# An LSTM kernel: one step's f32 input projection moved from ahead of step 0 into step 0's slot, in place of zero products

**Profile.** How to read it: one execution, slowest core, us unless ns; L and a number is a source line. 1 busy time by engine, 2 the same in 40 slices (tenths; PEclk the granted TensorE clock), 3 DMA queues, 4 the chain that set the end, 5 groups by cost and what they waited for, 6 DMA issues and landing times.

```text
span 697.9 us, 30543 instructions
## 1 busy us (share of the span) xinstructions
PE 690.0 (99%) x12391; PEld 327.8 (47%) x12391; DVE 502.6 (72%) x1863; ACT 327.9 (47%) x867; POOL 13.7 (2%) x40
## 2 busy tenths in 40 slices
PE   8999999999999999999999999999999999999997
PEld 2333444444444444444444444444444444444445
DVE  3889777777677777777777776777767777777665
ACT  4877444444443443544444444444444344354442
POOL 0010000000000000000000000000000000000000
PEclk9999999999999999999999999999999999999999
DMA  8711111011111011111011111101111101111100
GB/s 307 259 37 40 48 46 29 22 41 45 45 45 36 22 32 45 45 45 40 24 26 45 45 45 45 26 23 41 45 45 45 35 23 32 45 30 30 31 14 20
DMA packets 56871, 33.92 MB, mean 49 GB/s; under 512 B 6418, under 2 KB 55698, under 8 KB 55954
## 3 DMA queue, kind: packets, MB, share of 16 engines
q1 hardware_dynamic: 56464, 33.48, 17.2%
q10 hardware_dynamic: 386, 0.17, 0.1%
HBM read 25.24 MB, written 8.39 MB: 48 GB/s over the span
## 4 chain that ended last, share of the span: by engine, by line
PE 97%; DVE 1%; DMA 1%; ACT 0%; issue 0%; ACTq 0%; DVEq 0%
PE gates L693 46%; PE gates L700 43%; PE gates L714 4%; PE gates L707 2%; PE gates L737 1%; DMA x_raw<-in_x_dram 1%; PE gates L814 1%; ACT if_act L362 0%; ACT tc L373 0%; DVE x_first L654 0%; PE gates L721 0%; DVE ig L587 0%; DVE c L591 0%; PE gates L808 0%; DVE fc L585 0%
## 5 line engine op out<-in xcount | busy, mean ns | idle before, releaser
L693 PE MATMUL gates<-wx_part,x_part 128*32 128x512 f16 x5952 | 342.7, 379 | 0.0
L700 PE MATMUL gates<-wh_part,hT 128*32 128x512 f16 x5616 | 323.5, 379 | 0.3 <-DVE hT L622 0.3
L693 PEld LDWEIGHTS gates<-wx_part,x_part 128*32 128x32 f16 x5952 | 160.0, 97 | 164.0 <-issue 4.3
L700 PEld LDWEIGHTS gates<-wh_part,hT 128*32 128x32 f16 x5616 | 143.1, 97 | 160.6 <-DVE hT L611 33.1
L362 ACT ACTIVATE if_act<-gates,unscale 128x256 f32<-128x256 f32 x128 | 60.5, 473 | 325.2 <-PE gates L700 307.3
L585 DVE TENSOR_TENSOR fc<-if_act,c 128x128 f32<-128x128 f32 x128 | 37.4, 292 | 122.5 <-ACT if_act L362 122.4
L607 DVE SCALAR_TENSOR_TENSOR h_part<-tc,h_scale,o_act 128x64 f16<-128x64 f32 x240 | 63.9, 266 | 30.0 <-ACT tc L373 29.8
L342 ACT ACTIVATE gates<-bias_units,seed_scale 128x512 f32<-128x512 f32 x124 | 83.2, 671 | 0.0
L373 ACT ACTIVATE tc<-c 128x64 f32<-128x64 f32 x256 | 60.0, 308 | 30.5 <-DVE c L591 30.5
L611 DVE STREAM_TRANSPOSE hT<-h_part 128x64 f16<-128x64 f16 x240 | 58.9, 245 | 8.3
L368 ACT ACTIVATE o_act<-gates,unscale 128x128 f32<-128x128 f32 x128 | 62.9, 491 | 0.0
(11 more groups left out here) (73 smaller groups left out, 205.0 us busy)
## 6 DMA issues: line engine op xcount, KB each, us to landing
x_res<-in_x_dram SPq DMA_DIRECT2D x128, 64.0 KB, 1.9
x_raw<-in_x_dram SPq DMA_DIRECT2D x126, 64.0 KB, 1.9
out_dram<-out_buf SPq DMA_DIRECT2D x124, 64.0 KB, 1.6
wx_raw<-in_L_cond_Wx_dram SPq DMA_DIRECT2D x4, 1024.0 KB, 9.4
wh_raw<-in_L_cond_Wh_dram SPq DMA_DIRECT2D x3, 1024.0 KB, 14.5
wh_raw<-in_L_cond_Wh_dram SPq DMA_DIRECT2D x2, 512.0 KB, 17.6
out_dram<-out_buf SPq DMA_DIRECT2D x4, 48.0 KB, 2.3
x_raw<-in_x_dram ACTq DMA_DIRECT2D x2, 64.0 KB, 3.7
```

Of the source, the lines that this page charges most:

```text
L693: last = nc.tensor.matmul(gates[Q * j:Q * j + Q, s % PB, :], x_part[:, a, s % CH, m, :], unit_block(wx_part, b, m, j), start=False, stop=F ...
L700: last = nc.tensor.matmul(gates[Q * j:Q * j + Q, s % PB, :], hT[:, s % 2, a, m, :], unit_block(wh_part, b, m, j), start=False, stop=stop, ...
```

**Timings so far.**

| | before |
|---|---|
| median of three runs | 699.46 us |
| profiled execution, own time | 699.89 us |
| its span | 697.9 us |
| TensorE busy | 690.0 us (99%), 12391 matmuls |
| TensorE weight loads busy | 327.8 us (47%) |
| VectorE busy | 502.6 us (72%) |
| ScalarE busy | 327.9 us (47%) |
| TensorE's share of the chain that ended last | 97% |
| HBM read, written | 25.24 MB, 8.39 MB |

**Reference program.**

```python
x: (32, 128, 512) f32; cond_1024 (h0): (32, 512); Wx, Wh: (512, 2048); b: (2048,)

xW = jnp.einsum('ntd,dg->ntg', x, Wx) + b
def step(carry, xw_t):
    prev_h, prev_c = carry
    a = xw_t + prev_h @ Wh
    i = sigmoid(a[:, :512]); f = sigmoid(a[:, 512:1024])
    o = sigmoid(a[:, 1024:1536]); g = tanh(a[:, 1536:])
    next_c = f * prev_c + i * g
    next_h = o * tanh(next_c)
    return (next_h, next_c), next_h
# scanned over the 128 time steps, c starts at 0
return x + swapaxes(hs, 0, 1)
```

**Modification.** Ahead of step 0 the f32 projection is made for steps 0 to 2 only (three steps for each slice m instead of four), and `x_done` is raised by 3 there. The projection of step 3 (`x_full(3, m)` for the four slices) is made in the slot of step 0, where the 36 zero products were, and raises `x_done` by 1. Nothing else is changed.

```diff
             for m in range(M):
                 pe.wait_ge(wx_in[m], 16)
-                for s in range(CH):
+                for s in range(CH - 1):
                     last = x_full(s, m)
-            last.then_inc(x_done, CH)
+            last.then_inc(x_done, CH - 1)
             pe.wait_ge(hT_hi_ready, PARTS)
             for m in range(M - 1):
                 pe.wait_ge(wh_in[m], 16)
...
             for s in range(RAW):
                 if s == 0:
-                    warm_in(WARM_END)
+                    for m in range(M):
+                        last = x_full(CH - 1, m)
+                    last.then_inc(x_done, 1)
                 elif s == 1:
                     first_product(CH)
                 else:
```

**Outcome.** About level: a run takes 0.22% more time than it did.

| | before | after |
|---|---|---|
| median | 699.54 us (12 runs) | 700.84 us (12 runs) |
| lowest to highest | 698.92 to 700.32 | 699.76 to 704.45 |
| profiled execution, own time | 699.89 us | 700.37 us |
| its span | 697.9 us | 698.4 us |
| TensorE busy | 690.0 us | 688.8 us |

The ratio of the times is 1.0022 with a 95% interval of 1.0014 to 1.0030: slower by 1.30 us. The highest run also moved away from the median, from 0.8 us above it to 3.6 us.

A forecast was written before the change was run, and what follows sets the result against it. TensorE was taken to bound the kernel behind step 0, so the start of step 1's recurrent part sets the end. +0.8 us in the slot and -0.1 us ahead of it made +0.7 us: 700.2 us, range 699.0 to 702.0.

The forecast's parts named there:

- The slot, estimated at 0.8 us too much: Step 0's slot: about 3.45 us of projection where 2.64 us are offered, so step 1's recurrent part starts 0.8 us later.
- Whatever moves that start moves the end by as much: Behind step 0 TensorE has hardly a gap, so a shift of step 1's recurrent part reaches the kernel's end in full.
- No payment ahead of step 0, since step 0 waits for Wh: Ahead of step 0: 3.45 us of work go, but its product waits for Wh's loads; only -0.1 us, TensorE idles instead.
- The prediction's rival: Wh's last half lands nearer 26.8 us than 28.0; step 0 ends up to 0.9 us earlier, time 699.4 us or little under.
- The clock, taken as a tail of 703 us: Idle stretches between 21 and 26 us bring back TensorE's slow rate; the slot's 3.45 us and more double: 703 us or so.
- The sum of 0.7 us: Whole kernel: +0.8 us in step 0's slot and -0.1 us ahead of it, 0.1% of the time.
- "Within 0.2%": Outcome for the whole kernel: time within 0.2% of the kernel before, chance 0.80.
- "slower": Outcome for the whole kernel: slower than the kernel before by over 0.2%, chance 0.17.

The follow-up runs named there:

- the change again: The change itself, unaltered, measured on another chip beside 21 runs of the kernel before: 700.33 us, ratio 1.0011.

**Why the prediction was right in its range and short in its sum.**

The slowdown of 1.30 us has two causes of about the same size. The first acts in every execution: the slot of step 0, the stretch in which TensorE works while the other engines make step 0's hidden state, is overfilled. One step's f32 projection holds TensorE for 3.43 us, from 28.61 to 32.05 us; between the end of step 0's last product and its hidden state there were 2.6 us. The second acts in some executions: TensorE stands idle between the slices of Wh, the recurrent weights, and its granted clock falls to half for some 3 us ahead of the slot.

The first was shown by itself: with the slot lengthened by zero products, and nothing else of the change, the kernel took 700.16 us beside 699.40. With one of the projection's four slices put back ahead of step 0, so that the slot held 2.6 us, it took 699.41. The second was shown by itself too: with step 3's projection left out and the slot as before, the kernel took 700.46 us beside 699.40, and its 11 runs fell into two groups, four from 699.25 to 699.82 us with a mean granted clock of 0.999, seven from 700.29 to 701.32 us with 0.995 to 0.997. With the change's gaps filled with zero products the lower clock was gone from all runs, and 0.53 us (13 rounds) and 0.51 us (16 rounds) of loss were left.

**The slot, estimated at 0.8 us too much: right, a little too large.** The time from the landing of the first half of Wh's last slice to the start of step 1's recurrent part was 4.44 us before, 5.15 us in an execution of the change in which the clock stayed up, 5.17 us with the lengthened slot alone and 4.34 us with three slices. That is 0.7 us.

**"Whatever moves that start moves the end by as much": not quite.** Counted from the same landing up to the end of the span, the executions with an overfilled slot lose 0.5 to 0.6 us. In the kernel before, TensorE waited once more, in step 1's slot, for the hidden state, and step 2's recurrent part began 2.78 us after the start of that slot; in every kernel with an overfilled slot it began after 2.59 or 2.60 us. Behind that place the kernels run alike.

**No payment ahead of step 0, since step 0 waits for Wh: right.** 3.4 us of work went away there, and TensorE's idle time before the slices of Wh rose to 3.1 us in the profile, all of it released by loads. Step 0's last product ended at 28.6 us against 28.8, with loads that landed 0.9 us earlier. The prediction's rival, in which the last load lands early and that pays for the overfill, had its condition met in this execution, but the clock took the gain away. It is no gain of the change: with the projection of step 3 left out altogether, the time from the landing to step 1 was 4.32 us, 0.1 us less than before, and the runs in which the clock stayed up took as long as the kernel before.

**The clock, taken as a tail of 703 us and left out of the sum: this step failed.** The sum of 0.7 us holds only executions in which TensorE's clock stays up. In the profiled execution of the change, after idle stretches of 1.34 and 1.44 us between the slices of Wh, the granted clock averaged 0.53 from 24 to 26 us and 0.62 from 26 to 28 us, a mixture of its two levels of 1.2 and 2.4 GHz; the third slice's product took 1.94 us instead of 1.06, the zero records 1.42 us instead of 0.83, and the time from the landing to step 1 was 6.01 us instead of 5.15. That is 0.86 us more, neither nothing nor 3 us. The clock was back at 1.00 by 28 us, before the slot, so the projection itself took its 3.43 us; the prediction had it double there. The Trainium skill says in TensorE: Matmul & The Clock Gate, Part 1, that the throttled state is the default and that activity releases it; this trace agrees, with 0.53 behind the idle stretches and 1.00 where the kernel before was busy, while two other traces show 1.00 behind the same stretches.

How much of the median this makes goes with how often the clock falls. Where nine of 12 runs of the change had a mean granted clock under 0.998, it measured 1.30 us above the kernel before; on another chip, where two of 11 had, 0.66 us. There 16 rounds of zero products in the gaps gained only 0.15 us on the change, as there was little left to gain. What stays open is why the clock falls in one execution and not in the next, and what made the slowest run, 704.45 us: its mean granted clock, 0.995, is no lower than that of a run of 702.06 us, and it was not profiled.

The predicted 700.2 us lies under both medians of the change, 0.6 us under 700.84 and 0.1 us under 700.33; it is close where the clock seldom fell. The range of 699.0 to 702.0 holds both, the first with some luck, since half of its loss was in no term of the sum. Of the 23 runs three lie above it (702.06, 702.42 and 704.45 us). "Within 0.2%" had 0.80 and "slower" 0.17; the ratio of 1.0022 (1.0014 to 1.0030) lies just beyond that bound, on the side that was given 0.17, though its interval holds both.

**What to carry to other kernels.**

Work can be moved into a slot for free only up to the slot's room, read from the end of the work ahead to the event that releases what follows (here 2.6 us for 3.43 us of work); move the slices that fit and leave the rest where it was. Taking work away ahead of a wait for a load gained nothing here, and it can cost: look at the granted clock after the idle stretch that it leaves, in more than one execution. Where each run comes with its mean granted clock, sort the runs by it before looking for other causes of a spread. When two traces differ in when loads land, measure distances from the landing and not from the start of the span.

**What the runs showed of the hardware that was not expected.**

Idle stretches of 1.3 to 1.45 us between products of 1.06 us pulled the clock down in one execution and left it at 1.00 in two others with the same stretches (the change again, and the kernel without step 3's projection). So one profile does not settle whether a gap is harmless. The runs say more: they spread over 0.53 us with the gaps filled and over 2.1 us with the gaps alone, and a difference of 0.002 to 0.004 in a run's mean granted clock parted the two groups.

At the start of the kernel before, the weight loads of the f32 projection came in fours every 0.86 us up to 12.71 us and every 0.43 us from 13.33 us on, while the granted clock reads 1.00 in the whole stretch:

```profile
8.00:11.00 3.00, 2.53 (x12) 0.69 (x16) 2.54 (x2) 0.00 (x0) 0.00 (x0) 1.00 1.10 283
11.00:14.00 3.00, 3.00 (x24) 0.96 (x20) 1.54 (x2) 2.00 (x2) 0.35 (x1) 1.00 1.03 356
14.00:20.00 6.00, 6.00 (x60) 1.90 (x56) 2.39 (x7) 3.15 (x4) 0.35 (x1) 1.00 1.01 412
```

The counts show the pace: 12 records in 2.53 us, then 60 in 6 us. In these first microseconds the spacing of like instructions is a better witness than that column.

The landing of the first half of Wh's last slice lay between 25.86 and 26.95 us in the eight profiled executions, with the same order of loads in all, and at 25.86 and 26.48 us in two executions of the same kernel. That range of 1.1 us is nearly as large as the effect that was studied.
